# Gathers at every fourth slot from slot 88, and the rows' copy by d at slot 85

### Which function is being tuned?

```python
e = jnp.stack([tbl_0[ids[:, 0]], ..., tbl_38[ids[:, 38]]], axis=1)   # 1024 x 39 x 16

def _cin_layer(X0, Xi, W, b):            # W0: 128 x (39*39), W1 and W2: 128 x (39*128)
    H = W.shape[0]
    F0_, Fi = (X0.shape[1], Xi.shape[1])
    Wr = W.reshape(H, F0_, Fi)
    return jnp.einsum('hjk,bjd,bkd->bhd', Wr, X0, Xi) + b[None, :, None]

X0 = e; Xi = X0; res = []
for W, b in ((W0, b0), (W1, b1), (W2, b2)):
    Xi = _cin_layer(X0, Xi, W, b)
    res.append(Xi.sum(axis=2))
z = jnp.concatenate(res, axis=1)          # 1024 x 384
h = jnp.concatenate([z, dense_ctx], axis=1)
h = jnp.maximum(h @ W_top1 + b_top1, 0.0)
h = jnp.maximum(h @ W_top2 + b_top2, 0.0)
y = h @ W_top3
```

### What does the change do?

The gathers of a set, 39 in all, stood at slots 112, 115, ..., 157 of a block (16) and 0, 3, ..., 66 of the next (23), and the copy by d at slot 74. Now they stand at slots 88, 92, ..., 156 (18) and 0, 4, ..., 80 (21), and the copy by d at slot 85. Block 0, whose first 12 gathers are issued ahead of it, keeps its step of 3 for the other 27 (slots 0 to 78); its copy by d moves from slot 81 to 85, and its gathers for the next set begin at slot 88 as well. Nothing is computed otherwise, and the numbers of instructions are the same.

```diff
-BY_D_AT, BY_D_AT_0 = CHUNK_SLOTS + 34, 2 * CHUNK_SLOTS + 1
+BY_D_AT = 2 * CHUNK_SLOTS + 5
...
-GATHER_FROM, GATHER_STEP = 3 * CHUNK_SLOTS - 8, 3
+
+GATHER_FROM, GATHER_STEP, GATHER_STEP_0 = 2 * CHUNK_SLOTS + 8, 4, 3
 GATHERS_FIRST = -(-(SLOTS - GATHER_FROM) // GATHER_STEP)
...
                 for p in range(SLOTS):
-                    if prepares and p == (BY_D_AT if gathered == GATHERS_FIRST else BY_D_AT_0):
+                    if prepares and p == BY_D_AT:
                         by_d(k + 1)
...
-                    f, r = divmod(p, GATHER_STEP)
+                    f, r = divmod(p, GATHER_STEP if gathered == GATHERS_FIRST else GATHER_STEP_0)
                     if prepares and r == 0 and f + gathered < F:
```

### Where does the old version spend its time?

One profiled execution on the slowest core, in us unless ns is written; L12 is line 12 of the kernel. 1 busy time (PEld: TensorE's weight loads), 2 busy tenths in 40 slices (PEclk: granted clock), 3 DMA queues, 4 the chain that ended last, 5 costly groups with the idle time before them and its releaser, 6 DMA issues. The chain is left out here.

```text
span 1300.3 us, 26523 instructions
## 1 busy us (share of the span) xinstructions
PE 1225.9 (94%) x5812; PEld 980.2 (75%) x5812; DVE 1121.9 (86%) x2799; ACT 1032.3 (79%) x3023; POOL 904.7 (70%) x798
## 2 busy tenths in 40 slices
PE   0699999999999999999999998999999999999999
PEld 0367777878778877888778886888778788888676
DVE  0379999899988998899987999789988999989980
ACT  3168888799877888789887898789887999889872
POOL 7689778785887768786787769866787855535420
PEclk9989999999999999999999999999999999999999
DMA  7143342223322332223322333223422333211100
GB/s 241 31 90 83 79 83 66 56 75 80 79 62 51 78 81 65 63 55 91 77 64 47 84 80 67 66 53 81 82 65 48 78 78 84 61 50 44 38 17 1
DMA packets 161652, 90.17 MB, mean 69 GB/s; under 512 B 121594, under 2 KB 128334, under 8 KB 161233
## 3 DMA queue, kind: packets, MB, share of 16 engines
q1 hardware_dynamic: 149456, 83.25, 25.3%
q0 software_dynamic: 12032, 5.13, 3.1%
HBM read 21.20 MB, written 5.12 MB: 20 GB/s over the span
## 5 line engine op out<-in xcount | busy, mean ns | idle before, releaser
L761 ACT ACTIVATE terms<-ps_t,x_t 128x128 f32<-128x128 f32 x2560 | 849.6, 558 | 131.4 <-PE ps_t L1129 76.8
L921 DVE SCALAR_TENSOR_TENSOR dve_sum<-ps_t,x_t,dve_sum 128x128 f32<-128x128 f32 x1920 | 540.8, 343 | 59.5 <-PE ps_t L1129 54.0
L1127 PE MATMUL ps_t<-w_hi,x_hi 128*128 128x512 f32 (+1 forms) x1280 | 515.6, 403 | 19.0 <-issue 9.3
L1128 PE MATMUL ps_t<-w_lo,x_hi 128*128 128x512 f32 (+1 forms) x1280 | 502.4, 392 | 0.0
L1129 PE MATMUL ps_t<-w_hi,x_lo 128*128 128x512 f32 (+1 forms) x1280 | 501.7, 392 | 0.0
L379 POOL TENSOR_TENSOR z_lo<-z,z_hi 117x512 fp32r<-117x512 f32 (+1 forms) x216 | 280.7, 1300 | 247.9 <-ACT z_hi L699 246.1
L896 DVE TENSOR_REDUCE x<-terms 128x64 f32<-128x1408 f32 x256 | 411.8, 1609 | 0.0
L572 POOL DMA_INDIRECT emb<-in_tbl,ids_cur x273 | 266.9, 978 | 59.3 <-issue 44.5
L1127 PEld LDWEIGHTS ps_t<-w_hi,x_hi 128*128 128x128 f32 x1280 | 243.3, 190 | 78.8 <-issue 13.2
L1129 PEld LDWEIGHTS ps_t<-w_hi,x_lo 128*128 128x128 f32 x1280 | 243.2, 190 | 52.4
L1128 PEld LDWEIGHTS ps_t<-w_lo,x_hi 128*128 128x128 f32 x1280 | 244.1, 191 | 49.9
(11 more groups left out here) (147 smaller groups left out, 691.2 us busy)
## 6 DMA issues: line engine op xcount, KB each, us to landing
x_shifted<-x SPq DMA_DIRECT2D x651, 78.0 KB
x_copies<-x SPq DMA_DIRECT2D x93, 78.0 KB
emb<-in_tbl,ids_cur POOLq DMA_INDIRECT x273
x_diag<-rows_by_d SPq DMA_DIRECT2D x256, 9.8 KB
y_sb<-in_w SPq DMA_DIRECT2D x1, 2496.0 KB, 10.2
w_sb<-in_w SPq DMA_DIRECT2D x1, 2496.0 KB, 16.1
rows_by_d<-emb_by_d SPq DMA_DIRECT2D x8, 312.0 KB, 2.2
x_t<-rows_by_d SPq DMA_DIRECT2D x32, 78.0 KB, 2.2
```

What stands on the lines that cost most here:

```text
L761: ins = act.activation(terms[:, s % 2, :, JB * n + x], ps_t[place_of("bank", p)][:, H * x:H * (x + 1)], ACT.Copy, scale=x0_t[:, s, j:j + 1])
L921: dve.scalar_tensor_tensor(to, t_j, x0_t[:, s, j:j + 1], b1_sb[:, :] if n == 0 else mine, ALU.mult, ALU.add).then_inc(dve_steps, 1)
L1127: pe.matmul(ps, x1_hi[:, cols], w1_hi[:, js], start=True, stop=False)
L1128: pe.matmul(ps, x1_hi[:, cols], w1_lo[:, js], start=False, stop=False)
```

### How fast was the old version?

| what | before |
|---|---|
| median of 3 runs | 1300.88 us |
| the profiled execution | 1302.08 us, span 1300.3 us |
| TensorE matmuls busy | 1225.9 us (94%) |
| VectorE busy | 1121.9 us (86%) |
| ScalarE busy | 1032.3 us (79%) |
| GpSimd busy | 904.7 us (70%) |
| gathers (GpSimd, 273 issues) | 266.9 us, 978 ns each |
| products z and low parts z_lo (GpSimd) | 280.0 and 280.7 us, 1302 and 1300 ns each |
| granted TensorE clock, whole span | 0.99 |

### What did the forecast say?

TensorE was taken to bound the loop; 0.6 to 0.7 us saved in each of seven gathering blocks gives 4 to 5 us, for 1296.5 us, range 1289 to 1302.5.

### What happened to the run time?

Run time went up by 0.6%.

| kernel | median us | runs | ratio to the kernel before (95% interval) |
|---|---|---|---|
| before | 1300.91 | 18 | |
| changed | 1307.47 | 18 | 1.006 (1.0047 to 1.0074) |

The change makes the kernel slower: the medians lie 6.6 us apart (0.5%), the ratio with its interval is 1.006. The profiled execution of the changed kernel took 1310.09 us, its span is 1308.3 us.

A forecast was written before the change was run, and what follows sets the result against it.

The forecast's parts named there:

- A wait of 1 to 3 us at slot 88.: At slot 88 of each block, GpSimd was estimated to wait 1 to 3 us, the chain from copy to gather being tighter.
- falls into the 246.1 us that GpSimd waits for ScalarE anyway: GpSimd's estimated 1 to 3 us wait per block at slot 88 was to fall into its existing 246.1 us of waits.
- The gain, 0.6 to 0.7 us a block: In a block's last stretch, 0.6 to 0.7 of about 1.2 us idle saved; 4 to 5 us over seven blocks.
- stands at its own limit: In a block's last stretch, VectorE, busy 43.53 of 45 us, was said to make more gain unlikely.
- The 9.3 us at the loops' turns stay: At the loops' turns, the 9.3 us were expected to stay as they were.
- Seven blocks gather: Seven blocks were counted as gathering, at 0.6 to 0.7 us gain each, for 4 to 5 us.
- The named way to a slower time: SyncE brings next-chunk shifts and copies late, GpSimd stalls at slot 88; layer 0 some 1 us late per block; slower at 0.10.

### Why was the prediction wrong?

It said 1296.5 us, faster; measured were 1307.47 us, a ratio of 1.006. The main cause of the measured outcome is the wait for the next ids: GpSimd stands 5.0 to 5.6 us at slot 88 of each of six blocks, 32.1 us in all, and the stretch of block 3 in which it stands (slots 74 to 114) takes 37.24 in place of 33.80 us. With the ids issued 7.3 us earlier in that stretch and all else as in the change, it took 33.80 us again and the kernel 1282.06 us, 1.2% under the kernel before. With that wait and the later copy by d put into the kernel before, and no gather moved, it took 1307.58 us, against 1298.66 for the kernel before beside it and 1299.03 with the later copy alone.

Step by step:

- **"A wait of 1 to 3 us at slot 88."** Mis-sized: 5.35 us on average. The chain from the copy by d to the ids was seen, but three shifts were not costed. Each holds SyncE 0.75 us (median of 651), three of them 2.38 us; with two loads the ids went out 4.7 us after the copy's end, and they landed 2.3 us after that (median). GpSimd had 2.6 us of work in between. The durations stood in the trace of before (a shift 0.75 us, the ids 2.1 us to landing). So did nearly the whole wait: in block 3 the ids went out at 602.56 us there, while GpSimd was done with the product of slot 87 at 598.48. By these and the 2.1 us a gather at slot 88 would have waited about 6 us (an estimate) even without the copy's move, which delays the ids by 1.9 us only.
- **The wait "falls into the 246.1 us that GpSimd waits for ScalarE anyway".** This is the step that failed. The sum of an engine's idle time says how much work it could take in, not how late one item may be. From a product's low part to the layer-0 sum that needs it there are 8 slots, under 7 us at 33.8 us for 40 slots, and in the 34 us ahead of the wait in block 3 GpSimd's waits for ScalarE came in pieces of 0.5 to 2.8 us. Of the 5.2 us there, 3.44 us came through to TensorE. With the ids issued later still, and a wait of 9.1 us, it was 7.34 us (41.14 less 33.80).
- **The gain, 0.6 to 0.7 us a block, since VectorE "stands at its own limit".** Right in kind, wrong in size. With the ids early, block 3 takes 146.74 in place of 149.86 us. Its slots 114 to 154 went from 35.43 to 33.84 us, with VectorE busy 33.72 us of it. The 34.90 us for which it was busy there before were no floor: they were spent on the same 87 instructions, the most frequent of which took 344 ns there and 341 with the ids early. The floor was to be read from the stretch without gathers, 33.80 us for the same 158 matmuls and the same 87 instructions of VectorE.
- **The 9.3 us at the loops' turns stay.** They didn't quite: 7.6 us in the changed kernel. The stretch with the turn, left out of the sum as fixed, became 1.67 us shorter than before in block 3, the other half of the gain. Of that, 1.03 us are matmul time (41.91 to 40.88 us for 213 matmuls, the granted clock 0.96 before and 1.00 after), and the rest is shorter waits. Why the wait at the turn is shorter and the clock stays up was not isolated.
- **Seven blocks gather.** Only six have gathers from slot 88 on: block 6 takes only the rest of the last set.
- **The named way to a slower time: SyncE held by the later store and copy, GpSimd stalled at slot 88, 1 us in each of seven blocks, 1307 us.** GpSimd does stall at slot 88. The other half, SyncE held up with the shifts and copies of x0 by the later copy by d, is refuted: with the copy at slot 85 alone the kernel took 1299.03 us against 1298.66. That the time agrees with the measured 1307.47 us is luck: it was 7 us of loss and no gain, where the runs show a larger loss and a larger gain.

The sum, for block 3: +3.44 (wait) -1.30 (slots 114 to 154) -1.67 (turn) = +0.47 us. The blocks differ, so here is the whole passage from layer 1's first matmul of block 0 to that of block 7, in the profiled executions: 1034.1 us before, 1039.1 in the changed kernel, and 1016.4 in the changed kernel with early ids. So the gathers' new places are worth 17.8 us, and the wait takes 22.7 back (22.1 of them in slots 74 to 114 of six blocks, out of the 32.1 us that GpSimd waits). That leaves +5.0 us. With the gathers in their old places the wait costs less: the same passage takes 1041.9 us with it against 1029.9 with the later copy by d alone. The pair of profiled executions is 8.0 us apart; 3.6 more lie before that first matmul, which came at 77.94 in place of 74.38 us, with a granted clock of 0.89 in place of 0.97 up to there. In the other kernels of this study it came at 72.1 to 73.9 us, so this looks like scatter between executions. The last block gives 0.5 us back.

The Trainium skill (DMA: Bandwidth & Descriptors, section Anatomy of one DMA — SWDGE (gpsimd) path) gives, for transfers that GpSimd issues, about 2.0 us as the fixed cost, most of it completion. The ids are issued by SyncE and so don't go that way; their 2.3 us from issue to landing are near it. The larger part of the delay was in front of it, in SyncE's own queue: 4.7 us.

### What carries over to other kernels?

When an issue is moved closer to what feeds it, write down the whole chain with durations, and above all what the issuing engine does in its order between the link before and the transfer: here 2.38 us of shifts and two loads that had nothing to do with the ids. Look up, too, when the trace of before issues that transfer: here 4.9 us behind TensorE's first matmul of the slot at which it was to be needed. Compare its end with the slack of the next item that is due on the waiting engine, not with that engine's total idle time. And when a good rearrangement loses by one exposed wait, move that transfer up: one line's place turned a ratio of 1.006 into 0.988.

### What did the runs show of the hardware that was not expected?

- A wait is passed on through the engines' order. One wait of 5.2 us of GpSimd made ScalarE, which had the high part in its order ahead of its scaling, stand 4.0 us, and TensorE waited for both (1.6 us for the low part, and 0.9 us for ScalarE's scaling).
- A longer wait of TensorE cost more than itself. Where it stood 5.6 us, the granted clock of the stretch was 0.96, so part of it ran at the lower of the two levels (1.2 GHz), and the same 158 matmuls were busy 35.58 us in place of 33.80. Where it stood 1.6 us the clock was 1.00 and they were busy 34.60 us, so not all of the additional busy time is the clock's.
- At the loops' turns the clock fell in some executions and not in others, and the length of the wait alone does not tell which. In the kernel before, a wait of 2.25 us at the turn into block 4 went with a clock of 0.83 in the 10 us around it; with the copy by d at slot 85 alone, waits of 2.25 us (block 4) and 2.42 us (block 5) went with 1.00 and 0.83. In this order:

```profile
660.00:670.00 10.00, 7.75 (x28) 5.99 (x27) 6.71 (x19) 6.98 (x22) 7.96 (x7) 0.83 0.24 55
655.00:665.00 10.00, 7.75 (x35) 6.08 (x34) 7.30 (x20) 7.57 (x23) 8.05 (x8) 1.00 0.25 59
804.00:814.00 10.00, 7.58 (x28) 5.81 (x27) 6.71 (x18) 6.70 (x19) 7.95 (x7) 0.83 0.24 55
```

- In the first two of these rows TensorE is busy for the same 7.75 us; it did 28 matmuls at 0.83 and 35 at 1.00.
- The scatter between executions of one kernel goes with the granted clock. Of 13 executions of the kernel before, taken beside four of the changed ones, the times reach from 1296.54 us (clock 0.996) to 1303.40 and 1303.71 us (0.987 and 0.988).
